# Scores of the last two tiles from three bf16 parts in 64-row groups, and GpSimd quantising for the first two tiles

**Trace summary.** How to read it: one execution, slowest core, us unless ns; L and a number is a source line. 1 busy time by engine, 2 the same in 40 slices (tenths; PEclk the granted TensorE clock), 3 DMA queues, 4 the chain that set the end, 5 groups by cost and what they waited for, 6 DMA issues and landing times.

```text
span 85.0 us, 2448 instructions; the slowest of 8 cores (84.6 to 85.0 us)
## 1 busy us (share of the span) xinstructions
PE 75.6 (89%) x1008; PEld 56.4 (66%) x1008; DVE 65.1 (77%) x168; ACT 42.0 (49%) x102; POOL 37.0 (44%) x74
## 2 busy tenths in 40 slices
PE   4977999999999999999999999999998885877660
PEld 1324996549487558889877787696897474656540
DVE  3967949889984799357866498999999989999700
ACT  3913791004936124996898634488772324222120
POOL 6472299924899999991314630003630030000000
PEclk9999999999999999999999999999999999999999
DMA  0973000000000000000000000000000001000101
GB/s 5 202 191 127 0 0 12 0 0 4 0 0 8 0 0 0 8 0 0 4 8 0 0 8 0 0 8 0 0 8 0 0 0 31 7 24 8 31 0 31
DMA packets 1707, 1.53 MB, mean 18 GB/s; under 512 B 160, under 2 KB 1568, under 8 KB 1696
## 3 DMA queue, kind: packets, MB, share of 16 engines
q1 hardware_dynamic: 1424, 1.25, 6.2%
q10 hardware_dynamic: 272, 0.13, 0.5%
HBM read 1.11 MB, written 0.26 MB: 16 GB/s over the span
## 4 chain that ended last, share of the span: by engine, by line
PE 77%; DVE 7%; ACT 6%; issue 4%; POOL 4%; POOLq 0%
PE bank L782 18%; PE bank L810 15%; PE bank L828 11%; PE bank L868 6%; PE bank L769 4%; PE bank L795 3%; PE bank L889 2%; PE bank L739 2%; ACT hqT L521 2%; PE bank L883 2%; PE bank L876 2%; PE bank L851 2%; PE bank L838 2%; PE bank L898 2%; PE bank L730 1%
## 5 line engine op out<-in xcount | busy, mean ns | idle before, releaser
L672 DVE TENSOR_REDUCE tokq<-bank 128x1 f32<-128x384 f32 (+3 forms) x44 | 25.6, 635 | 7.3 <-PE bank L782 7.1
L580 ACT ACTIVATE pt<-bank 128x512 f32<-128x512 f32 (+1 forms) x44 | 21.5, 567 | 7.1 <-PE bank L810 7.0
L782 PE MATMUL bank<-kd,qs 32*128 32x128 f32 (+3 forms) x128 | 20.3, 461 | 0.0
L810 PE MATMUL bank<-qe,ks 32*128 32x128 f32 x320 | 18.3, 283 | 0.1
L503 POOL TENSOR_SCALAR_AFFINE_SELECT pt<-pt 128x512 f32<-128x512 f32 x16 | 10.3, 658 | 18.2 <-ACT pt L580 18.2
L810 PEld LDWEIGHTS bank<-qe,ks 32*128 32x128 f32 x320 | 16.2, 186 | 1.2 <-DVE tokq L672 0.3
L828 PE MATMUL bank<-pt,vaug 128*32 128x128 f32 x320 | 10.0, 274 | 0.0
L782 PEld LDWEIGHTS bank<-kd,qs 32*128 32x128 f32 x128 | 8.5, 184 | 2.1 <-issue 0.6
L828 PEld LDWEIGHTS bank<-pt,vaug 128*32 128x32 f32 x320 | 8.4, 110 | 2.1 <-ACT pt L580 1.4
L721 PE MATMUL bank<-warm 128*128 128x128 bf16 (+1 forms) x51 | 6.9, 281 | 1.2 <-DVE warm L630 1.2
L521 ACT ACTIVATE qe<-bank 128x128 f32<-128x128 f32 (+2 forms) x11 | 3.4, 329 | 8.6 <-PE bank L795 8.5
(11 more groups left out here) (106 smaller groups left out, 122.2 us busy)
## 6 DMA issues: line engine op xcount, KB each, us to landing
wraw<-w_ffn SPq DMA_DIRECT2D x3, 192.0 KB, 5.2
wa<-w_attn SPq DMA_DIRECT2D x1, 256.0 KB, 4.7
out<-ys SPq DMA_DIRECT2D x4, 64.0 KB, 1.6
xs<-x ACTq DMA_DIRECT2D x1, 128.0 KB, 3.0
xs<-x SPq DMA_DIRECT2D x1, 128.0 KB, 2.8
```

What stands on the lines that cost most here:

```text
L580: nc.scalar.activation(pt_of(i)[:, ss[0]:ss[-1] + 1, a, 0:w], scores_of("E", i, u)[:, 0:len(ss) * w].rearrange("p (s n) -> p s n", s=len(ss)),
L672: nc.vector.tensor_reduce(maxima(i, a, ss), v, AX, ALU.max, negate=True).then_inc(s_reduced, 1)
L782: last = nc.tensor.matmul(scores_of("C", i, u)[:, k * w:(k + 1) * w], qs[group(a), ss[k], tile(i)], kd[group(a), 0:w], start=False, stop=( ...
L810: last = nc.tensor.matmul(scores_of("E", i, u)[:, o:o + P], ks[group(a), s, tile(j)], qe[group(a), i, s, :], start=True, stop=True)
```

**Starting point.**

| what | value |
|---|---|
| time, median of 3 (lowest to highest) | 87.65 us (87.22 to 99.8) |
| the profiled execution: its time | 86.71 us |
| the profiled execution: span of the slowest core | 85.0 us |
| busy PE / DVE / ACT / POOL | 75.6 / 65.1 / 42.0 / 37.0 us |
| granted TensorE clock of the eight cores | 0.992 to 1.000 |
| chain that ended last, by engine | PE 77%, DVE 7%, ACT 6%, issue 4%, POOL 4% |
| row maxima on DVE (L672), 44 instructions | 25.6 us |
| exp on ACT (L580), 44 instructions | 21.5 us |
| dummy bf16 matmuls, 512 columns (L721), 10 instructions | 3.6 us |
| one store of a tile's output, issue to landing | 1.6 us |

**Task.**

```
x = x + attn(layernorm(x))
    q, k, v = Wq x, Wk x, Wv x          # 16 heads, 8 wide
    score = q . k / sqrt(8), causal; attn = softmax(score); out = Wo (attn . v)
x = x + ffn(layernorm(x))
    gate, up = fp4(x) . fp4(w_gate), fp4(x) . fp4(w_up)       # 128 -> 352
    h = silu(gate) * up
    return fp4(h) . fp4(w_down)                               # 352 -> 128
fp4(x): scale = max|block| / 6; round x / scale to 0, .5, 1, 1.5, 2, 3, 4, 6; times scale
```

**Modification.** For query tiles 2 and 3 the scores no longer use float32 products. q (of tiles 2 and 3) and k are projected once more (PD), and split into three bf16 parts: the top part (HI, ScalarE), the rest (RE, VectorE), the middle part (MI, ScalarE) and the low part (LO, VectorE). Twelve DMAs (STACKED) put the parts on top of one another in two tiles, qstack and kstack, in which each head has 8 slots of 8 rows in a 64-row group: six pairs of parts times 8 features, and rows of ones. One bf16 matmul over 64 rows is then one head's product. The negated row maximum is split into two bf16 parts (SPH on ScalarE, SPL on VectorE), turned by one small bf16 transpose, copied to 8 rows (TD), and put into qstack by one DMA for each batch of four heads (LS, eight DMAs in all), for which E waits. Tiles 0 and 1 keep the float32 path. For tiles 0 and 1 the steps nudged, quotient, rounder, rounded, rest and quantised of x and h move from VectorE to GpSimd. The steps have a new order on every engine. Cut to its core (of ORDER only pieces are shown):

```diff
+FIRST = 2
+WIDE = P // 2
+PLACES = 8
+PARTS = 3
+PAIRS = ((0, 0), (1, 1), (0, 1), (1, 0), (0, 2), (2, 0))
+ROWS = (0, 1, 2, 4, 5, 6)
+SHIFT_ROW = 3
+SHIFT_APART = 32
+ONES_BF16_PAIR = 0x3F803F80
+
+STACKED = [(side, c) for part in range(PARTS) for side in (1, 0) for c, pair in enumerate(PAIRS) if pair[side] == part]
...
+        "D.0.10:7 XNT.0:0 C.0.1:12 PQ:0 C.0.0:34 XNT.1:5 PK:6 TP:7 PD.1:5 S.0.1 S.0.0 PD.0:0 VP:5 C.1.0:16 S.1.0 "
+        "T.0.0:2 C.1.1:07 C.1.2:53 S.1.1 E.0.0:21 S.1.2 E.0.1:64 T.1.0:7 C.2.4:21 C.1.3:40 S.1.3 E.1.0:73 E.1.1:65 "
+        "S.2.4 C.2.5:30 S.2.5 T.1.1:7 C.2.1:14 S.2.1 W.0:3 C.2.2:65 C.2.0:70 S.2.0 S.2.2 PV.0.0.0:2 PV.0.2.0:2 "
+        "PV.0.3.0:2 PV.0.1.0:2 T.2.2:7 E.1.3:43 E.1.2:71 OT.0:6 T.2.0:3 C.2.3:02 S.2.3 C.2.6:45 S.2.6 C.2.7:76 S.2.7 "
+        "E.2.4:23 PV.1.2.0:1 PV.1.0.1:1 PV.1.1.0:1 PV.1.0.0:1 ONT.0:3 C.3.0:45 C.3.1:20 S.3.1 S.3.0 E.2.5:36 T.2.1:7 "
+        "PV.1.2.1:1 PV.1.3.1:1 PV.1.1.1:1 PV.1.3.0:1 E.2.0:73 T.2.3:6 OP.0:5 E.2.1:10 OT.1:3 C.3.3:64 S.3.3 E.2.3:72 "
+        "C.3.2:30 ONT.1:1 S.3.2 W.2:2 E.2.2:16 T.3.0:7 PV.2.0.1:4 PV.2.2.1:4 C.3.5:52 OP.1:3 E.2.7:71 S.3.5 E.2.6:60 "
...
+        "PV.2.1.2:4 E.3.1:31 C.3.7:25 S.3.7 PV.2.3.1:4 PV.2.2.2:4 PV.2.3.2:4 E.3.2:10 C.3.6:76 T.3.2:3 XT.0:2 OT.2:4 "
+        "S.3.6 E.3.3:05 G.0:2 ONT.2:1 U.0:4 OP.2:1 T.3.3:7 XT.1:5 PV.3.0.2:6 E.3.5:20 PV.3.1.1:6 PV.3.0.1:6 E.3.4:47 "
+        "PV.3.1.3:6 PV.3.0.3:6 PV.3.1.0:6 PV.3.1.2:6 E.3.6:25 E.3.7:03 G.1:4 U.1:7 PV.3.2.0:6 PV.3.2.1:6 PV.3.2.2:6 "
+        "PV.3.0.0:6 PV.3.3.0:6 PV.3.3.2:6 PV.3.2.3:6 PV.3.3.1:6 PV.3.3.3:6 XT.2:4 OT.3:6 G.2:4 ONT.3:6 U.2:1 OP.3:6 "
+        "D.1.7:2 HT.0:4 D.1.4:2 DN.0:4 D.1.35:2 XT.3:4 G.3:4 U.3:1 HT.2:7 D.1.3:2 DN.2:7 D.1.2:2 HT.1:7 D.1.1:2 DN.1:7 "
+        "HT.3:6 DN.3:6",
     "act":
-        "XNTD.0 TPD.0 XNTD.1 TPD.1 KD.0 KD.1 QS.1.0 TPD.2 QS.1.1 TPD.3 VD.0 QS.1.2 VD.1 QS.1.3 TD.0.0 X.0.2 X.0.3 "
-        "X.0.0 X.0.1 TD.1.0 X.1.1 X.1.0 X.1.3 X.1.2 OD.0 TD.3.1 TD.1.1 X.1.6 X.1.7 X.1.4 TD.2.1 W.2 X.1.5 OND.0 X.2.4 "
...
+        "w_rounder.2 w_rounded.2 K.1.1 w_rest.2 K.1.3 K.1.2 w_quantised.2 w_rounder.1 w_rounded.1 w_rest.1 RS.0 K.2.2 "
+        "K.2.0 w_quantised.1 K.2.1 RS.1 x_nudged.0 x_quotient.0 K.2.3 x_rounder.0 x_rounded.0 x_rest.0 x_nudged.1 "
+        "x_quantised.0 x_quotient.1 x_rounder.1 x_rounded.1 x_rest.1 x_quantised.1 K.3.0 K.3.1 RS.2 h_nudged.0 "
+        "h_quotient.0 K.3.2 K.3.3 h_rounder.0 h_rounded.0 h_nudged.1 h_rest.0 h_quantised.0 RS.3 h_quotient.1 "
+        "h_rounder.1 h_rounded.1 h_rest.1 h_quantised.1",
...
-        "OUT.1 OUT.0 OUT.2 OUT.3",
+        "LS.2.2 LS.2.0 LS.2.1 LS.2.3 LS.3.0 LS.3.1 LS.3.2 LS.3.3 OUT.0 OUT.2 OUT.1 OUT.3",
...
-    return u % A, range(u // A * k, u // A * k + k)
+    a = u % A if tile < FIRST else (0, 2, 1, 3)[u % A]
+    return a, range(u // A * k, u // A * k + k)
+
+
+def row(tile, u):
+
+    return u % A if tile < FIRST else A + u % 2
...
+        parts = [sb("qparts", [P, PARTS, HS], BF16), sb("kparts", [P, PARTS, S], BF16)]
+        rests = [sb("qrest", [P, HS]), sb("krest", [P, S])]
+        stacks = [sb("qstack", [P, PLACES, HS], BF16), sb("kstack", [P, PLACES, S], BF16)]
+        maxs = sb("maxs", [P, NT - FIRST, SLOTS, A])
+        shift = sb("shift", [P, (NT - FIRST) * SLOTS, 2, 2, 2], BF16)
+        shrow = sb("shrow", [2 * A, (NT - FIRST) * SLOTS, P], BF16)
...
+            sp.dma_start(wstack[:, :, :], w_stack).then_inc(wstack_loaded, 16)
...
+            sp.wait_ge(stack_filled, 3)
+            for side, c in STACKED:
+
+                part = PAIRS[c][side]
+                sp.wait_ge(split[side], (1, 3, 4)[part])
+                sp.dma_start(stacks[side][ROWS[c]::DH, :, :], parts[side][:, part, :]).then_inc(stack_loaded, 16)
...
+                if name == "LS":
+                    i, s = at
+                    sp.wait_ge(shift_drained, number("act", "TD", i, s))
+                    sp.dma_start(stacks[0][SHIFT_ROW::SHIFT_APART, s::SLOTS, tile(i - FIRST)], shrow[:, batch(i, s), :])\
+                        .then_inc(shift_loaded[batch(i, s)], 16)
...
+                elif name == "HI":
+                    n, = at
+                    if new(dense_projected[n], 1):
+                        act.wait_ge(dense_projected[n], 1)
+                    drain(parts[n][:, 0, :], bank_of("PD", n)[:, 0:HS if n == 0 else S]).then_inc(split[n], 1)
+                elif name == "MI":
+                    n, = at
+                    if new(split[n], 2):
+                        act.wait_ge(split[n], 2)
+                    drain(parts[n][:, 1, :], rests[n][:, :]).then_inc(split[n], 1)
+                elif name == "SPH":
+                    i, s = at
+                    if new(s_reduced, maxima_of(i, s)):
+                        act.wait_ge(s_reduced, maxima_of(i, s))
+                    drain(shift[:, batch(i, s), :, 0, :], maxs[:, i - FIRST, s, :].rearrange("p (r e) -> p r e", r=2)).then_inc(shift_hi, 1)
...
-                    drain(qe[:, i, k * b:k * b + k, :], bank_of("T", i, b)[:, 0:k * P].rearrange("p (s n) -> p s n", s=k)).then_inc(shift_drained, 1)
+                    if i < FIRST:
+                        drain(qe[:, i, k * b:k * b + k, :], bank_of("T", i, b)[:, 0:k * P].rearrange("p (s n) -> p s n", s=k)).then_inc(shift_drained, 1)
+                    else:
+                        drain(shrow[:, batch(i, b), :], bank_of("T", i, b).bitcast(BF16)[0:2 * A, 0:P]).then_inc(shift_drained, 1)
...
+            nc.vector.memset(stacks[0][:, :, :].bitcast(I32), 0).then_inc(stack_filled, 1)
...
+                elif name == "KF":
+                    h, = at
+                    nc.vector.memset(stacks[1][:, SLOTS * h:SLOTS * (h + 1), :].bitcast(I32), ONES_BF16_PAIR).then_inc(stack_filled, 1)
+                elif name == "RE":
+                    n, = at
+                    if new(split[n], 1):
+                        dve.wait_ge(split[n], 1)
+                    nc.vector.tensor_tensor(rests[n][:, :], bank_of("PD", n)[:, 0:HS if n == 0 else S], parts[n][:, 0, :], ALU.subtract)\
+                        .then_inc(split[n], 1)
+                elif name == "LO":
+                    n, = at
+                    if new(split[n], 3):
+                        dve.wait_ge(split[n], 3)
+                    nc.vector.tensor_tensor(parts[n][:, 2, :], rests[n][:, :], parts[n][:, 1, :], ALU.subtract).then_inc(split[n], 1)
+                elif name == "SPL":
+                    i, s = at
+                    if new(shift_hi, number("act", "SPH", i, s)):
+                        dve.wait_ge(shift_hi, number("act", "SPH", i, s))
+                    nc.vector.tensor_tensor(shift[:, batch(i, s), :, 1, :], maxs[:, i - FIRST, s, :].rearrange("p (r e) -> p r e", r=2),
+                                            shift[:, batch(i, s), :, 0, :], ALU.subtract).then_inc(shift_lo, 1)
...
+                elif name == "PD":
+                    n, = at
+                    claim(pe, new, name, n)
+                    if new(xnT_ready, HALVES):
+                        pe.wait_ge(xnT_ready, HALVES)
+                    if new(wstack_loaded, 16):
+                        pe.wait_ge(wstack_loaded, 16)
+                    first = HS if n == 0 else 0
+                    nc.tensor.matmul(bank_of("PD", n)[:, 0:S - first], wstack[:, n, :], xnT[:, first:S], start=True, stop=True).then_inc(dense_projected[n], 1)
...
+                elif name == "S":
+                    i, p = at
+                    w = P * (i + 1)
+                    if new(stack_loaded, 16 * len(STACKED)):
+                        pe.wait_ge(stack_loaded, 16 * len(STACKED))
+                    for u in range(UNITS * p, UNITS * (p + 1)):
+                        g, h = place(i, u)
+                        nc.tensor.matmul(scores_of("C", i, u)[:, 0:w], stacks[0][g, h, tile(i - FIRST)], stacks[1][g, h, 0:w],
+                                         start=False, stop=True, skip_group_check=True).then_inc(s_full[row(i, u)], 1)
...
+                elif name == "T":
+                    i, s = at
+                    claim(pe, new, name, i, s)
+                    if new(shift_lo, number("dve", "SPL", i, s)):
+                        pe.wait_ge(shift_lo, number("dve", "SPL", i, s))
+                    nc.tensor.transpose(bank_of("T", i, s).bitcast(BF16)[0:2 * A, 0:P],
+                                        shift[:, batch(i, s), :, :, :].rearrange("p r t e -> p (r t e)"), identb[:, :]).then_inc(shift_turned, 1)
...
+                elif name == "E":
+                    i, p = at
+                    claim(pe, new, name, i, p)
+                    s, = unit(i, UNITS * p)[1]
+                    if new(shift_loaded[batch(i, s)], 16):
+                        pe.wait_ge(shift_loaded[batch(i, s)], 16)
+                    for j in range(i + 1):
+                        for u in range(UNITS * p, UNITS * (p + 1)):
+                            g, h = place(i, u)
```

(176 more changed lines are left out.)

9 lines of the change are left out of this document (5 added, 4 removed), and 56 rows, old and new, of the table ORDER.

**Predicted.** TensorE was taken to bound the kernel from 12 to 65 us, then VectorE. Last PV at 58 to 59 us plus a tail of 19 to 20 gave a span near 78 us, so 80.5 us, range 76.5 to 85.5.

**After the run.**

| | time, median (range) | against the kernel before (95% interval) |
|---|---|---|
| kernel before, beside the experiments | 87.41 us (87.30 to 87.74) | 1 |
| changed kernel, first timing | 79.78 us (79.35 to 80.25) | 0.912 (0.897 to 0.926) |
| changed kernel, timed again | 80.04 us (79.22 to 80.34) | 0.914 (0.908 to 0.919) |

The change makes the kernel 8.6% faster. The first timing of the kernel before held executions of up to 99.8 us in which one die was disturbed; the ratios leave such executions out. The profiled execution of the changed kernel took 79.35 us, with a span of 77.6 us where it was 85.0.

What follows compares the result with a forecast made beforehand.

Steps and rivals of the forecast that it cites:

- TensorE bounds the kernel from 12 to 65 us: In the kernel before, TensorE is busy for 52.8 of these 53 us, VectorE for 42.4 and ScalarE for 30.1.
- The change takes some 18 us from TensorE: Score products of tiles 2 and 3 in bf16 need one instruction where float32 shows two, saving some 18 us.
- The first product: First score product of tiles 2 and 3: 15.1 us, estimated 5 us in bf16; their second: 12.8 us, estimated 4.5.
- VectorE binds next: Not all of TensorE's saving comes back, since VectorE still has some 42 us of work behind 12 us.
- The new work of splitting and filling: On VectorE, splitting k, q and the maxima, and one more fill, add about 4 us.
- The relief by GpSimd: Quantising x and h of tiles 0 and 1 leaves VectorE, about 4 to 5 us of it before 65 us.
- The last PV ends at 58 to 59 us instead of 65: End of the attention: the last PV was expected at 58 to 59 us instead of 65.
- the tail takes 19 to 20 us: Serial work of tile 3, 20 us before; perhaps 19 to 20 with leftovers of tiles 0 and 1 on GpSimd.
- the 78 of the sum: The last PV's end and the tail together were expected to give a span near 78 us.
- The way from the last maxima to the last PV grows by a DMA: A DMA, 1.6 us for a store, stands between the copy and the second product, lengthening the way to exp.
- The strongest way to the other side: Exposed DMAs, 1.5 us or so each, or TensorE's lost clock pay back the 18 us: about 90 us; slower 0.08.

**Why the prediction was right, and what it left out.**

The main cause: the kernel went from 87.4 to 80.0 us because two things came together, score products that cost TensorE 11.1 us instead of 27.9 us in tiles 2 and 3, and new lists of steps that let VectorE's row maxima run without waiting. Neither does it alone. With fast scores alone, in the old order, the kernel took 86.0 us; with the new order and GpSimd's part alone, on float32 scores, 94.3 us; with both, 78.2 us (scores from q and k rounded once to bf16, as in the 86.0 us), or 80.0 us in the form that keeps the scores exact enough by three bf16 parts. Moving the quantising of tiles 0 and 1 to GpSimd is the smaller part: with it back on VectorE the changed kernel took 81.6 us.

- TensorE bounds the kernel from 12 to 65 us: right for the new order, where with float32 scores it was busy for 60.5 of the 61 us from 12 to 73, and the time was 94.3 us. In the old order it was as busy, but not the only bound: with fast scores there the time was 86.0 us.
- The change takes some 18 us from TensorE, from 27.9 to an estimated 9.5 us: nearly right, the products took 11.1 us, so 16.8 us went. The first product was estimated at 5 us and took 5.4, the second at 4.5 and took 5.7.
- VectorE binds next, with some 42 us of work between 12 us and the last PV: right. It was busy for 42.8 of the 46 us from 12 to 58, and the idle time before its maxima fell from 7.3 to 0.5 us. That it binds is seen when its load rises: with the quantising of tiles 0 and 1 back on VectorE, 3.5 us more work, the kernel took 81.6 instead of 80.0 us. The two terms behind the 42 us fared differently. The new work of splitting and filling, put at 4 us, was 4.3 us (durations of VectorE's groups summed, 73.6 us with all of the quantising on it against 69.3 us in the kernel before). The relief by GpSimd, put at 4 to 5 us before 65 us, was at most 3.5 us in the whole kernel.
- The last PV ends at 58 to 59 us instead of 65, and the tail takes 19 to 20 us: both were somewhat off; it ended at 56.9 us, and the tail took 20.7 us. The two errors cancel by luck, and so the span of 77.6 us met the 78 of the sum. The work left to GpSimd did not shorten the tail, which was 20.0 us before. From span to time the sum adds 2.5 us without a row for it; in the profiled executions it was 1.7 us before and 1.8 us now.
- The way from the last maxima to the last PV grows by a DMA: right, it took 8.2 us instead of 6.6 us. From the issue of the last DMA to the product that needs it there are 2.4 us, in which ScalarE works on exps of earlier heads.
- The strongest way to the other side was that the eight and the twelve DMAs are each exposed, or the idler TensorE loses its clock, and the time is 90 us: the first did not come; all of the parts, stacks and DMAs together cost about 1.9 us, by 80.0 us against 78.2 us without them (rather 3 us at equal clock, by an estimate: without the parts the core at a clock of 0.997 took 73.5 us, with them the cores took 75.8 to 78.6 us). The second did not come in the changed kernel, where the granted clock of the profiled core is 1.00 in every stretch. But it is real: in the old order with fast scores the clock was 0.78 in the mean from 12 to 50 us, and in the new order without parts and DMAs the cores at 0.91 took 2.8 us longer than the one at 0.997.

What the prediction left out is that it took the new order as given. Its sum subtracts work from TensorE and lets VectorE fill the room. That step holds only if VectorE's list lets the maxima come early. In the old list the last two maxima of tile 3 stand behind tile 0's net, so with fast scores they still started at 55.5 us (in the changed kernel the last pair starts at 47.5 us), and of the 16 us only 1.4 came out, the lower clock taking its share. No run changed the order of these two maxima alone, so how much of the rest is theirs is not shown. The range held because the change did bring the order along; from the old order's trace alone, 80.5 us did not follow.

**What to carry to other kernels.**

Where every engine follows a fixed list, relief of the engine that binds is worth what the other lists let through: here 1.4 us with the old lists and 16.1 us with new ones, so ask which item of the next engine's list stands behind something late. A relieved TensorE also has gaps, and its clock can fall after them (0.78 in the mean in the old order): look for such gaps, and count a lower clock into the sum. That closing them keeps the clock is likely from the changed kernel, busy for 36.5 of 38 us at 1.00, but was not tried by itself. A slower engine as helper (GpSimd, 1.0 us for a step of 0.52 us) paid here, 1.6 us, in lists laid out for it; put into the old lists, which TensorE follows closely, the same move cost 9.3 us.

**What the runs showed of the hardware.**

TensorE's clock fell after short gaps. In the kernel before with only GpSimd's part added, TensorE had been busy for all of 50 to 55 us at a clock of 1.00; it then stood for 0.89 us and, up to 57.63 us, for 0.53 us; from 58 us on the granted clock was 0.50 to 0.52, and 0.51 from 60 to 65 us. In the old order with fast scores TensorE was busy for 31.2 of 38 us in the stretch in which the clock was 0.78; in the changed kernel, busy for 36.5 of 38 us, it was 1.00. The busy share alone does not tell it: in one execution of the new order with scores rounded once, one core was busy for 33.0 of these 38 us at 1.00, another for 35.1 us at 0.82.

Some of VectorE's smallest instructions were stretched to the end of one of GpSimd's. Two pairs in the timeline of the changed kernel:

```profile
40.04 0.64 POOL L565 TENSOR_SCALAR_AFFINE_SELECT pt<-pt 128x512 f32<-128x512 f32 x1 [0.80 <-ACT pt L657]
...
52.50 0.79 POOL L423 TENSOR_TENSOR h_quotient<-hh,h_inverse 128x352 f32<-128x352 f32 x1
```
```profile
40.08 0.62 DVE L417 TENSOR_SCALAR x_scale<-x_absmax 128x8 f32<-128x8 f32 x1
...
52.60 0.71 DVE L417 TENSOR_SCALAR x_scale<-x_absmax 128x8 f32<-128x8 f32 x1
```

An x_scale of 8 elements per partition took 0.17 us in the kernel before. Here it starts just after a GpSimd instruction and ends within 0.02 us of it, at 40.70 and 53.31 us. The mean of x_scale rose from 170 to 453 ns, that of h_scale from 177 to 303 ns; with the quantising back on VectorE they were 168 and 178 ns. The changed kernel run again had 453 ns for x_scale once more. Such stretching of VectorE (x_scale 1.1 us, h_scale 0.5 us, and 0.4 us of the shift's split) is 2 of the 3 us that moving the steps did not bring; the other is overlap, since the durations of VectorE's groups, summed, rose by 4.7 us where its busy time rose by 3.5. The Trainium skill's "GPSIMD Engine Reference" (Key points) says that GpSimd shares its SBUF interfaces with VectorE, and that VectorE's instructions contend if they are in a mode that uses two ports or have two SBUF inputs. The rows are in line with it, since x_scale took 278 to 453 ns in the mean in every kernel with the quantising of tiles 0 and 1 on GpSimd and 168 to 170 ns in the three without it; but in which mode x_scale ran no row shows, and that it was the port was not tried by itself. A reduction over 352 elements (h_absmax) took 520 ns before and after.

The twelve stack DMAs took 2.3 us (six of 128 KB) and 2.2 us (six of 64 KB) in the median from issue to landing, 2.0 to 3.2 us in all. The Trainium skill's "DMA: Bandwidth & Descriptors" (Anatomy of one DMA) gives about 2.0 us as the fixed part of a transfer that GpSimd issues; these came from the sync engine's queue, and the number is close to it. The store of a tile, 64 KB from the same queue, took 1.6 us, less than that.
